# Self-attention over 2048 items: p transposed by VectorE and DMA in place of TensorE, row sums from the attend matmul

### Which function is being tuned?

```python
q = jnp.einsum('bmd,de->bme', x, Wq)
k = jnp.einsum('bmd,de->bme', x, Wk)
v = jnp.einsum('bmd,de->bme', x, Wv)
r = jnp.einsum('bmd,de->bme', x, Wr)
scores = jnp.einsum('bme,bne->bmn', q, k)
alphas = jax.nn.softmax(scores, axis=2)
new_e = jnp.einsum('bmn,bne->bme', alphas, v)
return jax.nn.relu(r + new_e)
```

### Which lines change?

The exponentials go unnormalised into `probs` and, for the lower block, directly into the block-diagonal image `p_diag`; GpSimd copies the upper block. DMA swaps the 32x32 blocks off the diagonal between partitions, once a chunk, and VectorE transposes 32x32 blocks of the image into `diag_t`. A column of ones beside v makes `attend` deliver the row sums too; VectorE takes their reciprocals and scales and adds r in one operation a tile. TensorE's transposes, the copies out of PSUM, the reduction for the sums and GpSimd's normalisation are gone. The order of the work in each engine's step changes, and `attend` and what follows move two steps later.

```diff
-    XT_RING, EV_RING = 4, 4
+    XT_RING, EV_RING = 4, 8
+    W = 2 * P + 1
...
-        pt_ps = ps("pt_ps", [P, 512])
-        att_ps = ps("att_ps", [P, 512])
+        att_ps = ps("att_ps", [P, T, 256])
...
+            def swap(r):
+                s = r // C % 2
+                for b in range(2):
+                    for a in range(2):
+                        to, of = b * M + a * S, b * M + (1 - a) * S
+                        sp.dma_start(p_diag[to:to + S, s, :, :, b, (1 - a) * S:(2 - a) * S]
+                                     .rearrange("p c t j -> p (c t) j"),
+                                     probs[of:of + S, s, :, :, a * S:(a + 1) * S].rearrange("p c t j -> p (c t) j"))\
+                          .then_inc(swapped[s], 16)
...
+                elif exists(i - 3):
+                    sp.wait_ge(expanded, i - 1)
+                    swap((r - 3) % U)
...
# TensorE
             def attend(j, r):
-                pe.wait_ge(pt0_copied, j * 2 + 2)
-                pe.wait_ge(pt1_copied, j * 2 + 2)
+                pe.wait_ge(pt_ready, j + 1)
...
-                    last = pe.matmul(att_ps[:, t * D:(t + 1) * D], diag_t[:, r % 2, t],
-                                     ev[:, r % EV_RING, t, P:2 * P], start=True, stop=True)
+                    last = pe.matmul(att_ps[:, t, 0:D + 1], diag_t[:, r % 2, t],
+                                     ev[:, r % EV_RING, t, P:W], start=True, stop=True)
...
             def step(i, k, r):
-                if exists(i - 3):
-                    transpose_p(i - 3, (r - 3) % U)
                 if exists(i + 1):
                     project_t(i + 1, (r + 1) % U)
+                if exists(i - 5):
+                    attend(i - 5, (r - 5) % U)
                 if exists(i):
                     product(i, r, 0)
                     product(i, r, 1)
-                if exists(i - 3):
-                    attend(i - 3, (r - 3) % U)
...
# ScalarE
+                act.activation(probs[:, r // C % 2, r % C], shifted[:, r % 2], ACT.Exp).then_inc(exp_ready, 1)
+                act.activation(p_diag[M:, r // C % 2, r % C, :, 1], shifted[M:, r % 2], ACT.Exp).then_inc(exp_ready, 1)
...
             def step(i, k, r):
-                if exists(i - 3):
-                    copy_pt(i - 3, (r - 3) % U)
+                if exists(i - 1):
+                    copy_scores(i - 1, (r - 1) % U)
                 if exists(i + 1):
                     round_t(i + 1, (r + 1) % U)
-                if exists(i - 4):
-                    rectify(*at(i, k, r, -4))
+                if exists(i - 1):
+                    copy_prod(i - 1, (r - 1) % U, 1)
+                    exponentials(i - 1, (r - 1) % U)
                 if exists(i):
                     copy_prod(i, r, 0)
-                    copy_scores(i, r)
-                    copy_prod(i, r, 1)
-                if exists(i - 1):
-                    exponentials(i - 1, (r - 1) % U)
+                if exists(i - 5):
+                    rectify(*at(i, k, r, -5))
...
# VectorE
+            def transpose_p(j, k, r):
+                dve.wait_ge(swapped[r // C % 2], (k * 2 + r // (2 * C) + 1) * 64)
+                if past(j, 2):
+                    dve.wait_ge(att_ready, j - 1)
+                dve.transpose(diag_t[:, r % 2].rearrange("p t m -> p (t m)"),
+                              p_diag[:, r // C % 2, r % C].rearrange("p t b m -> p (t b m)")).then_inc(pt_ready, 1)
             def inverses(j, r):
...
+                dve.wait_ge(att_ready, j + 1)
+                dve.reciprocal(row_inv[:, r % 2], att_ps[:, :, D:D + 1]).then_inc(inv_ready, 1)
...
             def add_residual(j, r):
...
-                dve.tensor_tensor(y_pre[:, r % 2], att_ps[:].rearrange("p (t d) -> p t d", t=T),
-                                  ev[:, r % EV_RING, :, 0:P], ALU.add).then_inc(y_added, 1)
+                for t in range(T):
+                    last = dve.scalar_tensor_tensor(y_pre[:, r % 2, t], att_ps[:, t, 0:D], row_inv[:, r % 2, t],
+                                                    ev[:, r % EV_RING, t, 0:P], ALU.mult, ALU.add)
+                last.then_inc(y_added, 1)
             def step(i, k, r):
-                if exists(i - 3):
-                    copy_pt(i - 3, (r - 3) % U)
-                if exists(i - 2):
-                    sums(i - 2, (r - 2) % U)
-                    inverses(i - 2, (r - 2) % U)
+                if exists(i + 3):
+                    transpose_x(*at(i, k, r, 3))
+                if exists(i - 1):
+                    maximum(i - 1, (r - 1) % U)
                 if exists(i + 1):
                     rest_of_t(i + 1, (r + 1) % U)
-                if exists(i + 3):
-                    transpose_x(*at(i, k, r, 3))
-                if exists(i - 1):
-                    maximum(i - 1, (r - 1) % U)
-                if exists(i - 3):
-                    add_residual(i - 3, (r - 3) % U)
+                if exists(i - 5):
+                    inverses(i - 5, (r - 5) % U)
+                    add_residual(i - 5, (r - 5) % U)
+                if exists(i - 4):
+                    transpose_p(*at(i, k, r, -4))
...
# GpSimd
+            def expand(r):
+                pool.tensor_copy(p_diag[0:M, r // C % 2, r % C, :, 0], probs[0:M, r // C % 2, r % C])\
+                    .then_inc(expanded, 1)
...
                 if exists(i - 1):
                     shift(i - 1, (r - 1) % U)
                 if exists(i + 3):
-                    split_x(i + 3, (r + 3) % U)
+                    round_x((r + 3) % U)
+                if exists(i - 1):
+                    await_p(i - 1)
+                if exists(i + 3):
+                    rest_of_x(i + 3, (r + 3) % U)
+                if exists(i - 1):
+                    expand((r - 1) % U)
```

More of the change, by code:

```diff
@@ L67, in recommender_self_attention @@
         mv_lo = sb("mv_lo", [P, 2, T, W3], fp32r)
-        ev = sb("ev", [P, EV_RING, T, 2 * P])
+        ev = sb("ev", [P, EV_RING, T, W])
         scores = sb("scores", [P, 2, T, M])
         shifted = sb("shifted", [P, 2, T, M])
-        probs = sb("probs", [P, 2, T, M])
+        probs = sb("probs", [P, 2, C, T, M])
+        p_diag = sb("p_diag", [P, 2, C, T, 2, M])
         row_max = sb("row_max", [P, 2, T, 1])
-        row_sum = sb("row_sum", [P, 2, T, 1])
         row_inv = sb("row_inv", [P, 2, T, 1])
-        p_norm = sb("p_norm", [P, 2, T, M])
         diag_t = sb("diag_t", [P, 2, T, P])
@@ L111, in recommender_self_attention @@
         exp_ready = sem("exp_ready")
-        sum_ready = sem("sum_ready")
+        expanded = sem("expanded")
+        swapped = [sem(f"swapped_{s}") for s in range(2)]
+        pt_ready = sem("pt_ready")
         inv_ready = sem("inv_ready")
[L114 to L117, removed]
         att_ready = sem("att_ready")
@@ L161, in reload @@
                 load(c + SLOTS, s)
+            def swap(r):
[7 more added lines that the diff above has]
+                          .then_inc(swapped[s], 16)
             def step(i, k, r):
                 if r % C == 0:
+                    if exists(i) and exists(i + U):
+                        reload(k * SLOTS + r // C, i, r // C)
                     j, kj, rj = at(i, k, r, -6)
@@ L167, in step @@
                         store(kj * SLOTS + rj // C, j, rj // C)
-                    if exists(i) and exists(i + U):
-                        reload(k * SLOTS + r // C, i, r // C)
+                elif exists(i - 3):
+                    sp.wait_ge(expanded, i - 1)
+                    swap((r - 3) % U)
             for c in range(SLOTS):
@@ L243, in step @@
                     product(i, r, 1)
-                if exists(i - 3):
-                    attend(i - 3, (r - 3) % U)
-            run(pe, step, -1, QUADS + 3)
+            run(pe, step, -1, QUADS + 5)
         @block.scalar
@@ L253, in _ @@
             act.wait_ge(zeros_ready, 2)
-            act.activation(probs[:, 0, 0, 0:1], diag_t[:, 0, 0, 0:1], ACT.Exp)
+            act.activation(probs[:, 0, 0, 0, 0:1], p_diag[:, 0, 0, 0, 0, 0:1], ACT.Exp)
             act.wait_ge(w_t_ready, 1)
@@ L270, in copy_prod @@
                     act.wait_ge(y_added, j - EV_RING + 1)
-                act.copy(ev[:, r % EV_RING, 2 * pair:2 * pair + 2],
+                act.copy(ev[:, r % EV_RING, 2 * pair:2 * pair + 2, 0:2 * P],
                          prod[:, 2 * pair:2 * pair + 2, RC:W3]).then_inc(prod_copied, 1)
@@ L283, in exponentials @@
                 act.wait_ge(shift_ready, j + 1)
[L284 to L296, removed]
+                if past(j, 4):
+                    act.wait_ge(pt_ready, j - 3)
+                act.activation(probs[:, r // C % 2, r % C], shifted[:, r % 2], ACT.Exp).then_inc(exp_ready, 1)
+                act.activation(p_diag[M:, r // C % 2, r % C, :, 1], shifted[M:, r % 2], ACT.Exp).then_inc(exp_ready, 1)
             def rectify(j, k, r):
@@ L305, in step @@
             def step(i, k, r):
-                if exists(i - 3):
-                    copy_pt(i - 3, (r - 3) % U)
+                if exists(i - 1):
```

(67 more changed lines are left out.)

### What did one profiled run look like?

The page is one execution under the profiler, slowest core; times in us unless marked ns, Lnnn a source line. Parts: engine busy times, 40 slices in busy tenths (PEclk is TensorE's granted clock), DMA queues, the critical chain, the costliest instruction groups (busy, mean ns, idle before and its releaser), DMA issues.

```text
span 1028.9 us, 27153 instructions
## 1 busy us (share of the span) xinstructions
PE 1009.3 (98%) x6404; PEld 971.5 (94%) x6404; DVE 895.2 (87%) x2053; ACT 950.7 (92%) x2308; POOL 778.9 (76%) x1031
## 2 busy tenths in 40 slices
PE   5999999999999999999999999999999999999996
PEld 4999999999999999999999999999999999999995
DVE  4888888888888888888888888888888888888886
ACT  3899999999999999999999999999999999999996
POOL 4777777777777777777777777777777777777773
PEclk9999999999999999999999999999999999999999
DMA  8567766766766676677667667766766776676642
GB/s 133 104 125 148 138 124 136 142 130 128 143 135 124 139 140 129 127 142 138 122 140 138 129 125 146 136 123 140 137 130 128 143 136 122 138 141 128 130 96 82
DMA packets 666193, 134.72 MB, mean 131 GB/s; under 512 B 534592, under 2 KB 666176, under 8 KB 666176
## 3 DMA queue, kind: packets, MB, share of 16 engines
q1 hardware_dynamic: 665888, 134.39, 66.1%
q10 hardware_dynamic: 288, 0.13, 0.0%
HBM read 67.37 MB, written 67.11 MB: 131 GB/s over the span
## 4 chain that ended last, share of the span: by engine, by line
PE 92%; issue 2%; DVE 2%; POOL 2%; ACT 2%; DMA 0%; POOLq 0%; SPq 0%; ACTq 0%; DVEq 0%
PE att_ps L232 21%; PE prod L213 17%; PE prod L211 16%; PE prod L212 16%; PE t_ps L194 6%; PE t_ps L195 5%; PE t_ps L196 5%; PE pt_ps L222 5%; POOL shifted L419 1%; DVE xt L345 1%; ACT mv_hi L264 1%; ACT diag_t L294 1%; DVE row_max L349 0%; POOL xt_lo L412 0%; DVE mv_lo L337 0%
## 5 line engine op out<-in xcount | busy, mean ns | idle before, releaser
L412 POOL TENSOR_TENSOR xt_lo<-xt,xt_hi 128x512 fp32r<-128x512 f32 x256 | 331.3, 1294 | 20.5
L213 PE MATMUL prod<-mv_hi,xt_lo 128*128 128x384 f32 x1024 | 346.8, 339 | 0.0
L211 PE MATMUL prod<-mv_hi,xt_hi 128*128 128x384 f32 x1024 | 345.6, 337 | 0.5 <-ACT scores L280 0.5
L212 PE MATMUL prod<-mv_lo,xt_hi 128*128 128x384 f32 x1024 | 344.4, 336 | 0.0
L419 POOL TENSOR_TENSOR shifted<-scores,row_max 128x256 f32<-128x256 f32 x256 | 157.0, 613 | 205.2 <-DVE row_max L349 205.0
L271 ACT COPY ev<-prod 128x512 f32<-128x512 f32 x512 | 298.3, 583 | 7.9 <-PE prod L213 1.7
L232 PE MATMUL att_ps<-ev,diag_t 128*128 128x128 f32 x2048 | 269.5, 274 | 3.3 <-DVE diag_t L367 2.3
L232 PEld LDWEIGHTS att_ps<-ev,diag_t 128*128 128x128 f32 x2048 | 264.6, 191 | 4.0 <-ACT diag_t L294 4.0
L375 DVE TENSOR_TENSOR y_pre<-att_ps,ev 128x512 f32<-128x512 f32 x256 | 176.8, 691 | 50.5 <-PE att_ps L232 43.3
L337 DVE TENSOR_TENSOR mv_lo<-t_ps,mv_hi 128x512 fp32r<-128x512 f32 x256 | 177.1, 692 | 37.2 <-ACT mv_hi L264 26.8
L211 PEld LDWEIGHTS prod<-mv_hi,xt_hi 128*128 128x128 f32 x1024 | 192.8, 188 | 12.9 <-issue 1.5
(11 more groups left out here) (29 smaller groups left out, 893.7 us busy)
## 6 DMA issues: line engine op xcount, KB each, us to landing
x_in<-in_r_x_dram SPq DMA_DIRECT2D x512, 128.0 KB, 3.3
out_dram<-y_out SPq DMA_DIRECT2D x128, 512.0 KB, 3.4
w_in<-in_L_rec_Wr_dram ACTq DMA_DIRECT2D x1, 64.0 KB, 2.1
w_in<-in_L_rec_Wq_dram SPq DMA_DIRECT2D x1, 64.0 KB, 2.3
w_in<-in_L_rec_Wv_dram ACTq DMA_DIRECT2D x1, 64.0 KB, 2.2
w_in<-in_L_rec_Wk_dram SPq DMA_DIRECT2D x1, 64.0 KB, 2.3
```

The source lines that it names most:

```text
L211: pe.matmul(o, xh, mv_hi[:, r % 2, t], start=True, stop=False)
L212: pe.matmul(o, xh, mv_lo[:, r % 2, t], start=False, stop=False)
L213: last = pe.matmul(o, xl, mv_hi[:, r % 2, t], start=False, stop=True)
L412: pool.tensor_tensor(xt_lo[:, r % XT_RING], xt[:, r % 2], xt_hi[:, r % XT_RING], ALU.subtract).then_inc(xt_lo_ready, 1)
```

### How fast was the old version?

| | |
|---|---|
| median of 3 runs | 1031.83 us (1031.34 to 1032.43) |
| the profiled execution | 1030.67 us, span 1028.9 us |
| busy, PE (matmul) | 1009.3 us (98%) |
| busy, ACT (ScalarE) | 950.7 us (92%) |
| busy, DVE (VectorE) | 895.2 us (87%) |
| busy, POOL (GpSimd) | 778.9 us (76%) |
| DMA queue q1, share of 16 engines | 66.1% |
| chain that ended last | PE 92%, issue 2%, DVE, POOL and ACT 2% each |

### What was predicted before the run?

A once-a-quad loop (scores, cast, rest of t, reciprocal, adds, relu) was to bound: 3.99 us, about 0.1 for hand-overs, less overlap, taken as 4.03. At 0.12 x 256 = 31 us more, it predicted 1062 us, range 1015 to 1090.

### Faster or slower?

Change in run time: +3.4%.

1067.13 us median (1067.04 to 1067.44) against 1031.97 us; ratio 1.0342, 95% interval 1.0324 to 1.036. The change makes the kernel 35.2 us slower.

A forecast was written before the change was run, and what follows sets the result against it.

The forecast's parts named there:

- hand-overs: Passing work between engines in the loop from scores through adds and relu; estimated to add about 0.1 us a quad.
- TensorE's own pace without the transposes: TensorE's 3.91 us a quad less 0.22 us of p transposes: 3.69 us, a 56 us gain if only TensorE counted.

### Why was the prediction right, and where its cause was wrong?

**The outcome.** The prediction said slower, 1062 us; measured were 1067.1 us against 1032.0 us. In the steady part a quad got 0.106 us longer, where the prediction had 0.12 us. The main idea held: the removed transposes only turn into waits of TensorE, because a loop between ScalarE and the engines that follow it closes once a quad and is longer than TensorE's own work. TensorE now waits for VectorE's transposed p ahead of the attend, 117.7 us in all.

**The main cause.** It is the loop through the softmax, which the prediction did not see. In ScalarE's new step the copy of the scores, the max on VectorE, the shift on GpSimd, two exponentials, the copy of r and v and the relu follow one another, and the next copy of scores comes only then: 4.02 us a quad against 3.91 before. Before, the max of a quad came one step after its scores, so this loop had two steps to close, and VectorE did not wait ahead of the max. After, it waits for the scores in every quad, 73.4 us in all. Busy us, mean ns, idle us before it, over the run:

```profile
L349 DVE TENSOR_REDUCE row_max<-scores 128x4 f32<-128x256 f32 x256 | 96.5, 377 | 0.0
...
L337 DVE TENSOR_REDUCE row_max<-scores 128x4 f32<-128x256 f32 x256 | 107.5, 420 | 73.4 <-ACT scores L278 73.4
```

Moving the relu, one step late, ahead of the exponentials, with the same instructions, brought the kernel to 1040.1 us and 3.92 us a quad. With the second exponential (0.415 us on ScalarE) moved to GpSimd instead, it took 1042.6 us and 3.93 us a quad.

**The step that failed.** The prediction named another loop as the cause: ScalarE copies the scores and casts t, VectorE forms the rest of t, the reciprocals and four adds, and the relu waits for these ahead of the next scores. It added this up to 3.99 us and estimated 4.03 us with the hand-overs. Letting the relu take a quad that was added one step earlier opens this loop, and the kernel stayed at 1066.6 us. The loop is real but shorter than the one through the softmax: it shows itself when the second exponential is off ScalarE, and then the relu waits for the adds in every quad, 0.43 us, and a quad takes 3.93 us. Against 3.912 us before that is 0.014 us a quad, 3.6 us in all, where the prediction had 0.12 us and 31 us. The whole kernel is then 10.6 us slower than before (1042.6 against 1032.0), the other 7 us at its ends.

The loop was mis-sized by 0.1 us. The adds were put at 4 x 0.292 = 1.168 us; one measured 0.345 us, but four in a row overlap to 1.13 us. For the hand-overs the prediction gave 0.1 us without a row, and took off less for overlaps. With the durations of the kernel after, the terms add up to 2 x 0.358 + 0.586 + 0.692 + 0.173 + 1.13 + 0.632 = 3.93 us, which is what a quad measured where this loop sets the pace, so hand-overs and overlaps cancel. One overlap: the relu started at 506.62 us, the copy behind it at 507.16, 0.54 us later for a relu of 0.63 us. So the size of the forecast came out right by luck in part: a loop that was put too long stood in for one that had been missed.

**What is left of the expected gain.** With the relu one step late and the second exponential left out (half of the image of p stays zero), the kernel takes 982.4 us at 3.69 us a quad, and TensorE is 96% of the chain. The prediction had put TensorE's own pace without the transposes at 3.69 us, and the kernel then at 977 us (1032 less 56 is 976). But this kernel does not only open the two loops, it also takes 0.415 us a quad of work off ScalarE. With both exponentials on ScalarE and the relu ahead of them, ScalarE's instructions stood one behind another for 3.91 us a quad without a wait, more than TensorE's 3.69. That the change with all of its work could reach 982 us is not shown.

**DMA and GpSimd.** The prediction said that neither would bind, and in the change neither does: no engine waited for a swap, and GpSimd was busy for 67%; only its shift is a link of the softmax loop. But GpSimd had less room than that share suggests. With the second exponential moved to it and the relu one step late, it took 3.89 us from one shift to the next, waiting only for itself, and the kernel stayed at 1023.0 us.

**The ends.** The prediction left them out. From the last product's end to the end of the program it takes 24.0 us after (1041.26 to 1065.3) and 14.0 us before (1014.88 to 1028.9), as attend and what follows come two steps later and VectorE and TensorE then take turns. Some 8 of the 35 us lie outside the steady part (1067.1 - 256 x 4.018 = 38.5 us against 1032.0 - 256 x 3.912 = 30.5 us).

**Small operations.** One add of 512 columns took 0.691 us before, four of 128 that also multiply take 1.13 us after for the same elements. The Trainium skill, "VectorE: DVE Perf Modes", in its section on the TRN2 errata, says that operations which read SBUF pay a fixed extra latency in each instruction, so that many small tiles pay it many times. The trace agrees in direction (1.13 against 0.691 us), though one operand of each add lies in PSUM and the operation is not the same.

### What carries over to other kernels?

When a change reorders the steps of engines, follow every chain that leaves an in-order engine and comes back to it within one step, and add each up; the longest sets the pace, and finding one that is long enough does not show that it is the longest. A loop that is nearly as long hides behind it, so open them one at a time and then together before naming the cause. An engine with a third of its time idle may have no room for one more operation: add up its times from start to start before giving it work. And when the loops are open, look for the engine that then follows itself without a wait: here it was ScalarE, at 3.91 us a quad.

### What did the runs show of the hardware?

TensorE's clock fell in the last 20 us of the kernel after. The matmuls of the timeline there:

```profile
1041.22 1.16 PE L232 MATMUL att_ps<-ev,diag_t 128*128 128x129 f32 x8
1045.03 2.09 PE L232 MATMUL att_ps<-ev,diag_t 128*128 128x129 f32 x8 [2.64 <-DVE diag_t L343]
1049.17 2.09 PE L232 MATMUL att_ps<-ev,diag_t 128*128 128x129 f32 x8 [2.06 <-DVE diag_t L343]
```

The granted clock from 1045 to 1065 us is 0.50, the level of 1.2 GHz, after a wait of 2.64 us; the attend of a quad takes 2.09 us in place of 1.16, and TensorE waits 2.06 us for VectorE between two. Four attends at this level cost 4 x 0.93 = 3.7 us of the longer end.

On ScalarE, neighbours overlap at times and not always: the copy of scores starts 0.54 us after a relu of 0.63 us, but the second exponential starts 0.44 us after the first, which takes 0.42 us. The same pair can do either: in the kernel after the relu starts 0.61 us after a copy of r and v of 0.59 us, without an overlap, and with the second exponential on GpSimd and the relu one step late 0.47 us after one of 0.57 us (from 505.18 to 505.65 us of its timeline). What decides it was not tried.
